# Macaron layer on eight cores: expert weights, biases, copies and small TensorE units issued at other places

## What was changed

- Stage A: the first four weight tiles are issued at once, the others one per batch behind them. The biases come in as one row each and are spread over the partitions by sixteen matmuls with a row of ones, evicted by ScalarE, in every second block from 20 on.
- The table of pages is turned into a row by a matmul with the identity and a VectorE copy, not by way of DRAM.
- First expert stage: the eighteen copies go out one in every three pages; the QK weights are loaded from pages 24 and 44 on.
- Attention: `t2`, `t3`, `rk` and `lg` stand at position 0, in front of `qk`; the statistics and normalizations of the two layer norms lie in other steps, one or two later, and the routing's small parts with them.
- The weights are loaded again from the SyncE queue instead of GpSimd's; the first three pages of the second expert stage are loaded ahead of the meta data.

```diff
@@ fill_units
+        for kind, at in (("t2", -17), ("t3", 12)):
+            if (u - at) % 4 == 0 and 0 <= (u - at) // 4 < NBLK:
+                out.append((u, 0, kind, ((u - at) // 4, 0)))
+        if (u - 31) % 16 == 0 and 0 <= (u - 31) // 16 < NBAT:
+            out.append((u, 0, "rk", (NBAT + (u - 31) // 16, 0)))
+        if (u - 14) % 4 == 0 and 0 <= (u - 14) // 4 < NBLK:
+            out.append((u, 0, "lg", ((u - 14) // 4, 0)))
         if 0 <= g < NBLK // 2:
             out.append((u, 0, "qk", (g, j)))
-        for kind, at in (("t2", -18), ("t3", 11)):
...
-                out.append((u, 1, kind, ((u - at) // 4, 0)))
-        if (u - 29) % 16 == 0 and 0 <= (u - 29) // 16 < NBAT:
-            out.append((u, 1, "rk", (NBAT + (u - 29) // 16, 0)))
-        if (u - 13) % 4 == 0 and 0 <= (u - 13) // 4 < NBLK:
-            out.append((u, 1, "lg", ((u - 13) // 4, 0)))
@@ tensor_program
     def experts(c):
-        q.landed(k.s_tab[2 * c + 1:2 * c + 2], 0)
+        q.wait_ge(k.s_te, c + 1)
+        q.wait_ge(k.s_e, 16 * NBLK * c)
+        t.matmul(k.ps[0:1, 0:128], k.tabcol[:, c:c + 1], k.cb[:, 256:384], start=True, stop=True).then_inc(k.s_tr, 1)
+        q.wait_ge(k.s_tab, c + 1)
...
+    def spread_bias(i):
+        j, at = i // NE, 512 * (i % NE)
+        q.landed(k.s_eb[j:j + 1], 0)
+        q.wait_ge(k.s_be, i - 1)
+        t.matmul(bank(k, 6 + i % 2), k.cb[0:1, 128:256], k.eb[0][j][0:1, at:at + 512], start=True, stop=True).then_inc(k.s_bt, 1)
@@ vector_program
+        if u % 4 == 1:
+            b = (u + 19) // 4
+            if 0 <= b < NBLK:
+                v.drain()
+                stats(1, b, k.x1[:, b % 8, :], u)
...
+        if u % 4 == 2:
+            b = (u - 10) // 4
             route_part(u, "X")
             v.drain()
-            stats(2, (u - 9) // 4, k.x1[:, (u - 9) // 4 % 8, :], u)
...
+            if 0 <= b < NBLK:
+                stats(2, b, k.x1[:, b % 8, :], u)
...
         if (u + 20) % 4 == 0 and 0 <= (u + 20) // 4 < NBLK:
-            first_residual((u + 20) // 4, u)
...
-        if (u + 19) % 4 == 0 and 0 <= (u + 19) // 4 < NBLK:
-            b = (u + 19) // 4
+            first_residual((u + 20) // 4)
+        if (u + 18) % 4 == 0 and 0 <= (u + 18) // 4 < NBLK:
+            b = (u + 18) // 4
...
             norm(1, b, k.xn2[:, b % 2, :], k.x1[:, b % 8, :])
-        if (u - 10) % 4 == 0 and 0 <= (u - 10) // 4 < NBLK:
-            b = (u - 10) // 4
+        if (u - 11) % 4 == 0 and 0 <= (u - 11) // 4 < NBLK:
+            b = (u - 11) // 4
@@ gpsimd_program
-            p.dma_start(k.eb[0][j][:, :], k.eb_d[j:j + 1, :].partition_broadcast(128)).then_inc(k.s_eb[j], 16)
+            p.dma_start(k.eb[0][j][0:1, :], k.eb_d[j:j + 1, :]).then_inc(k.s_eb[j], 16)
...
-    expert_weights(0)
+    for j in range(4):
+        expert_weights(j)
+    expert_biases()
     for m in range(NBAT):
-        if m + 1 < 16:
-            expert_weights(m + 1)
-        if m == 0:
-            expert_biases()
+        if 1 <= m and m + 3 < 16:
+            expert_weights(m + 3)
...
+    q.wait_ge(k.s_xl, 24)
     p.dma_start(k.wqk[:, :, 0:DM], k.wqkv_d[:, :, 0:DM]).then_inc(k.s_wb[0], 16)
+    q.wait_ge(k.s_xl, 44)
     p.dma_start(k.wqk[:, :, DM:2 * DM], k.wqkv_d[:, :, DM:2 * DM]).then_inc(k.s_wb[1], 16)
@@ sync_program
     for i in range(NPAGE):
         page(0, i)
-        if i < 16:
-            q.wait_ge(k.s_wk[i], 16)
-            y.dma_start(k.wkc_d[i], k.wk[0][i][:, :]).then_inc(k.s_wc[i], 16)
+        j = i // 3
+        if i % 3 == 2 and j < 16:
+            q.wait_ge(k.s_wk[j], 16)
+            y.dma_start(k.wkc_d[j], k.wk[0][j][:, :]).then_inc(k.s_wc, 16)
...
+    for i in range(3):
+        page(1, i)
     q.landed_upto(k.s_x2o, NBLK)
...
-    for i in range(NPAGE):
+    for i in range(3, NPAGE):
         page(1, i)
```

More of the change, by code:

```diff
@@ L27 @@
 FAR = 1.0e9
+SPREAD = list(range(20, 20 + 4 * NE, 2))
 LAG = 3
@@ L33 @@
 R_XNA = 12
-U0, U1 = -20, 4 * NBLK + 27
+U0, U1 = -20, 4 * NBLK + 28
 def chunks_of(b):
@@ L48, in fill_units @@
             out.append((u, 0, "t", (old, 0)))
+        for kind, at in (("t2", -17), ("t3", 12)):
[5 more added lines that the diff above has]
+            out.append((u, 0, "lg", ((u - 14) // 4, 0)))
         if 0 <= g < NBLK // 2:
             out.append((u, 0, "qk", (g, j)))
-        for kind, at in (("t2", -18), ("t3", 11)):
-            if (u - at) % 4 == 0 and 0 <= (u - at) // 4 < NBLK:
-                out.append((u, 1, kind, ((u - at) // 4, 0)))
-        if (u - 29) % 16 == 0 and 0 <= (u - 29) // 16 < NBAT:
-            out.append((u, 1, "rk", (NBAT + (u - 29) // 16, 0)))
-        if (u - 13) % 4 == 0 and 0 <= (u - 13) // 4 < NBLK:
-            out.append((u, 1, "lg", ((u - 13) // 4, 0)))
         if 0 <= old < 4 * NBLK:
@@ L76 @@
 PARTS = {p: i for i, p in enumerate(
-    [(26, "P"), (27, "P"), (28, "P"), (28, "X"), (28, "Y"), (30, "P"), (31, "P"), (32, "P"), (32, "X"), (32, "Y"),
-     (33, "P"), (33, "X"), (33, "Y"), (34, "P"), (35, "P"), (36, "P"), (36, "X")])}
+    [(27, "P"), (28, "P"), (29, "P"), (29, "Y"), (30, "P"), (32, "P"), (33, "P"), (33, "Y"), (34, "P"), (34, "X"),
+     (34, "Y"), (35, "P"), (36, "P"), (37, "P"), (37, "Y"), (38, "P"), (38, "X")])}
 UNIT_AT = {(kind, which): i for i, (_, _, kind, which) in enumerate(UNITS)}
@@ L169, in build_nc @@
     k.ebc_d = nc.dram_tensor("ebc", [2, 128, NE * 512], BF16, kind="ExternalOutput").ap()
-    k.tab_d = nc.dram_tensor("tab", [2, 128], U32, kind="ExternalOutput").ap()
     held = []
@@ L198, in build_nc @@
     k.gate = sb("gate", [128, 2, NBLK], F32)
-    k.tabcol = sb("tabcol", [128, 2], U32)
+    k.tabcol = sb("tabcol", [128, 2], BF16)
     k.tabrow = sb("tabrow", [1, 2, 128], U32)
@@ L296, in build_nc @@
     k.s_eb = sems("expert_bias", 2)
+    k.s_bt = sem("bias_spread")
+    k.s_be = sem("bias_spread_out")
     k.s_wk = sems("expert_w", 16)
+    k.s_wl = sem("expert_w_again")
+    k.s_el = sem("expert_bias_again")
     k.s_wb = sems("attn_w", 4)
@@ L306, in build_nc @@
     k.s_ys = sems("ys_out", 3)
-    k.s_tab = sems("tab", 4)
+    k.s_tr = sem("table_turned")
+    k.s_tab = sem("table_row")
     k.s_g = sems("ysg_in", 2)
@@ L314, in build_nc @@
     k.s_mt = sems("meta_in", 3)
-    k.s_wc = sems("expert_copy", 18)
+    k.s_wc = sem("expert_copy")
     k.s_x2g = sems("x2_gathered", 4)
@@ L443, in experts @@
             if i == 0:
-                for j in range(16):
-                    q.wait_ge(k.s_wk[j], 16 * (c + 1))
+                for j in range(16 * (c == 0)):
+                    q.wait_ge(k.s_wk[j], 16)
+                if c:
+                    q.wait_ge(k.s_wl, 256)
             q.wait_ge(k.s_pge, n + 1)
@@ L569, in turn_xa @@
         m.then_inc(k.s_tp, 1)
+    def spread_bias(i):
[3 more added lines that the diff above has]
+        t.matmul(bank(k, 6 + i % 2), k.cb[0:1, 128:256], k.eb[0][j][0:1, at:at + 512], start=True, stop=True).then_inc(k.s_bt, 1)
     for b in range(NBLK + 5):
+        if b in SPREAD:
+            spread_bias(SPREAD.index(b))
         if b >= 8 and b % 4 == 0:
@@ L583, in tensor_program @@
             logits(b - 1, k.xnaT[:, (b - 1) % 2, :, :], logit_cols(m) + NE * j).then_inc(k.s_lg, 1)
+    q.wait_ge(k.s_be, 2 * NE)
     experts(0)
@@ L744, in table @@
         v.tensor_copy(k.tabcol[:, c:c + 1], k.tf[:, :]).then_inc(k.s_te, 1)
+        q.wait_ge(k.s_tr, c + 1)
+        v.tensor_copy(k.tabrow[0:1, c, :], k.ps[0:1, 0:128]).then_inc(k.s_tab, 1)
     offsets = ExpertOffsets(v)
@@ L805, in recip, with first_residual @@
             v.drain()
-    def first_residual(b, u):
+    def first_residual(b):
         q.landed(k.s_g, b)
@@ L812, in first_residual @@
                                op0=ALU.mult, op1=ALU.add).then_inc(k.s_x1, 1)
-        route_part(u, "X")
-        v.drain()
-        stats(1, b, k.x1[:, b % 8, :], u)
     def evict(i):
@@ L859, in evict_all @@
                 evict(i)
[L861 to L865, removed]
     for i in range(5):
@@ L881, in vector_program @@
     table(0)
-    q.landed(k.s_eb[0:1], 0)
-    q.landed(k.s_eb[1:2], 0)
-    q.landed(k.s_tab[1:2], 0)
+    q.wait_ge(k.s_be, 2 * NE)
+    q.wait_ge(k.s_tab, 1)
     for i in range(NPAGE):
@@ L896, in vector_program @@
             v.drain()
-        if (u - 9) % 4 == 0 and 0 <= (u - 9) // 4 < NBLK:
+        if u % 4 == 1:
[3 more added lines that the diff above has]
+                stats(1, b, k.x1[:, b % 8, :], u)
+            elif route_part(u, "Y"):
+                v.drain()
+        if u % 4 == 2:
+            b = (u - 10) // 4
             route_part(u, "X")
             v.drain()
-            stats(2, (u - 9) // 4, k.x1[:, (u - 9) // 4 % 8, :], u)
-        elif u % 4 == 1:
-            alone(u)
+            if 0 <= b < NBLK:
+                stats(2, b, k.x1[:, b % 8, :], u)
+            elif route_part(u, "Y"):
+                v.drain()
         if 0 <= u < 4 * NBLK:
@@ L906, in vector_program @@
         if (u + 20) % 4 == 0 and 0 <= (u + 20) // 4 < NBLK:
```

(156 more changed lines are left out.)

## The computation

```python
def _L0_attn_ref(x, w_qkv, w_proj, b_proj):      # 16 heads of 64, blocks of 128 tokens
    qkv = x @ w_qkv                               # each query block sees its own block and both neighbours
    scores = einsum(q, k over 3 blocks) * D ** -0.5
    scores = where(abs(distance) <= 128 and key in the sequence, scores, -inf)
    return softmax(scores) @ v @ w_proj + b_proj

def _L0_ffn_ref(x, router_w, router_b, expert_w, expert_b):   # 8 experts, top 1
    probs = softmax(xt @ router_w + router_b)
    gate, idx = max(probs), argmax(probs)
    return gate * (xt @ expert_w[idx] + expert_b[idx])

# x: (32, 2048, 1024)
x = x + 0.5 * _L0_ffn_ref(_layernorm(x), ...)
x = x + _L0_attn_ref(_layernorm(x), ...)
x = x + 0.5 * _L0_ffn_ref(_layernorm(x), ...)
```

## Baseline

| | before |
|---|---|
| device time, median of 3 (lowest, highest) | 2835.11 us (2804.1, 3044.22) |
| the profiled execution: its time, its span | 2795.66 us, 2794.1 us |
| cores, shortest to longest span | 2738.5 to 2794.1 us |
| mean granted TensorE clock of that core | 0.962 |
| busy: TensorE, VectorE, ScalarE, GpSimd | 82%, 64%, 46%, 41% |
| DMA moved, mean rate | 315.94 MB, 113 GB/s |
| chain that ended last: TensorE, DMA, VectorE | 57%, 11%, 10% |

### One profiled run, no edit

How to read it: one execution, slowest core, us unless ns; L and a number is a source line. 1 busy time by engine, 2 the same in 40 slices (tenths; PEclk the granted TensorE clock), 3 DMA queues, 4 the chain that set the end, 5 groups by cost and what they waited for, 6 DMA issues and landing times.

```text
span 2794.1 us, 65096 instructions; the slowest of 8 cores (2738.5 to 2794.1 us)
## 1 busy us (share of the span) xinstructions
PE 2277.3 (82%) x20784; PEld 1423.4 (51%) x20784; DVE 1781.9 (64%) x3828; ACT 1294.4 (46%) x3375; POOL 1154.0 (41%) x1532
## 2 busy tenths in 40 slices
PE   1333379996999899989999989899999999639998
PEld 1222135553666565556556656566556656414554
DVE  2666223333677777777777777777778777626775
ACT  4777112221555555555555555555555555302221
POOL 0322100002444545445455455454554554535554
PEclk9999999997999999999999999999999999769999
DMA  7999895446111102111111111111111111757886
GB/s 174 253 264 250 177 303 165 135 134 158 39 47 32 62 32 59 42 54 47 47 47 59 37 59 47 47 54 44 58 47 47 47 39 63 245 118 239 270 273 210
DMA packets 113286, 315.94 MB, mean 113 GB/s; under 512 B 24578, under 2 KB 24964, under 8 KB 105924
## 3 DMA queue, kind: packets, MB, share of 16 engines
q0 software_dynamic: 42048, 152.68, 20.3%
q1 hardware_dynamic: 60692, 140.48, 16.2%
q10 hardware_dynamic: 10224, 18.62, 1.8%
HBM read 214.08 MB, written 125.18 MB: 121 GB/s over the span
## 4 chain that ended last, share of the span: by engine, by line
PE 57%; DMA 11%; DVE 10%; issue 6%; ACT 6%; DVEq 6%; another core or an unknown queue 1%; POOL 1%; ACTq 1%; SPq 0%; POOLq 0%
PE PS L452 15%; PE PS L528 11%; PE PS L534 8%; PE PS L541 4%; DMA xa<-x 4%; PE PS L488 4%; DMA xpg<-xs 4%; PE PT L503 4%; PE PS L480 3%; PE PS L556 3%; ACT p L979 2%; DVE mv L610 2%; DVE x L811 2%; PE PT L430 2%; DVEq L614 2%
## 5 line engine op out<-in xcount | busy, mean ns | idle before, releaser
L1105 POOL TENSOR_SCALAR p<-p,rec 128x384 bf16<-128x384 bf16 (+1 forms) x1024 | 579.9, 582 | 701.3 <-DVE rec L803 699.2
L979 ACT ACTIVATE p<-PS,nmin 128x384 bf16<-128x384 f32 (+1 forms) x1024 | 572.1, 564 | 548.4 <-DVE nmin L796 540.1
L796 DVE TENSOR_REDUCE nmin<-PS 128x2 f32<-128x768 f32 (+1 forms) x512 | 471.2, 920 | 352.4 <-PE PS L488 334.6
L528 PE MATMUL PS<-xnT,wqk 128*128 128x256 bf16 x4096 | 490.6, 273 | 1.1 <-DVE xnT L832 1.1
L528 PEld LDWEIGHTS PS<-xnT,wqk 128*128 128x128 bf16 x4096 | 391.2, 98 | 45.2 <-issue 1.8
L534 PE MATMUL PS<-wv,xnT 128*128 128x512 bf16 x1024 | 266.1, 407 | 76.0 <-ACT kT L997 55.7
L503 PE MATMUL PT<-cb_sb,p 128*128 128x128 bf16 x2944 | 251.3, 221 | 51.6 <-DVE pT L826 22.3
L826 DVE COPY pT<-PT 128x768 bf16<-128x768 bf16 (+1 forms) x512 | 271.8, 531 | 5.9 <-PE PT L503 5.0
L452 PE MATMUL PS<-wl,xlT 128*128 x1136 | 263.4, 386 | 10.2 <-DVE yo L789 8.9
L452 PE MATMUL PS<-wk,xsT 128*128 x1136 | 264.0, 387 | 1.0 <-issue 1.0
L1082 POOL DMA_INDIRECT ysg<-ys,slot x64 | 65.8, 1028 | 468.4 <-DMA ys<-yst 328.3
(11 more groups left out here) (115 smaller groups left out, 3348.3 us busy)
## 6 DMA issues: line engine op xcount, KB each, us to landing
xa<-x SPq DMA_DIRECT2D x64, 512.0 KB
xb<-x SPq DMA_DIRECT2D x64, 512.0 KB
xpg<-xs SPq DMA_DIRECT2D x71, 256.0 KB
ys<-yst ACTq DMA_DIRECT2D x71, 256.0 KB, 2.4
xlg<-xs SPq DMA_DIRECT2D x71, 256.0 KB
wk<-ew POOLq DMA_DIRECT2D x16, 1024.0 KB, 19.3
wkc<-wk SPq DMA_DIRECT2D x16, 1024.0 KB, 19.9
x<-x SPq DMA_DIRECT2D x64, 256.0 KB, 3.4
```

Source lines behind the costliest of these rows:

```text
L528: m = t.matmul(bank(k, out, 256 * a, 256), k.wqk[:, kk, 128 * (f0 + a):128 * (f0 + a + 1)], k.xnT[:, g % 2, kk, :], start=(kk == 0), stop= ...
L796: v.tensor_reduce(k.nmin[:, u % 4, 2 * pair:2 * pair + 2], bass.AP(k.ps, 1024 * pair, [[4096, 128], [512, 2], [1, w]]), axis=AX.X, op=ALU. ...
L979: a.activation(k.p[:, u % 4, w * h:w * (h + 1)], bank(k, h, 0, w), AF.Exp, bias=k.nmin[:, u % 4, h:h + 1], scale=-1.0, accum_out=k.sums[:, ...
L1105: m = p.tensor_scalar(x, x, k.rec[:, u % 4, h:h + 1], 1.0, op0=ALU.mult, op1=ALU.mult)
```

## A guess before measuring

The prediction took TensorE as the bound nearly everywhere behind the first stage, and summed 35 (first expert stage) + 40 (attention) + 8 (before the second expert stage) + 8 (first stage) = 91 us off near 2800 us: 2710 us, range 2655 to 2775 us.

## Measured

New time over old: 0.958, so faster.

The changed kernel takes 2705.26 us (median of 4 runs, 2689.85 to 2716.42), against 2832.64 us before on the same chip (median of 4); the ratio of the comparable runs is 0.958, 95% interval 0.948 to 0.968. Forecast were 2710 us.

What follows compares the result with a forecast made beforehand.

Steps and rivals of the forecast that it cites:

- the bank rotation: Attention: small units in front of QK spare V and projection waits for ScalarE's evictions; 77 us, counted half: 40 us.
- The warning in the prediction: Attention: transposes follow their normalization more closely and QK needs the last bank of the step before, so half is counted.
- First expert stage: First expert stage: spread copies and later QK weights let TensorE pace it from its start; 35 us off.
- Before the second expert stage: Before the second expert stage: three pages loaded ahead of the meta data and no table through DRAM give 8 us.
- Stage A: First stage, DMA share 1.01: 2 MB of spread biases go, of some 69 MB; 8 us off.

## Looking back

### Why the forecast time was right and its largest step wrong

The time was forecast to 5 us (2710 us, measured 2705.26 us), and that is in part luck. The forecast took 91 us off a time near 2800 us; the kernel before had a median of 2832.64 us, and the medians lie 127 us apart. A starting point 33 us too low and a gain 36 us too small cancelled. The terms of the gain missed in both directions. What was said, and what was measured:

**Main cause.** Attention (with its score, QK, V and projection matmuls on TensorE) gave 84 of the 130 us that the median core gained (1797.7 to 1714.0 us), and it did so because VectorE's statistics and normalizations of the two layer norms were moved apart, into other steps of a block. With them (and ScalarE's logarithm and exponential between them) put back, and the small TensorE units (transposes, logits, ranks) left in front of QK, attention took 1798 us, all of the gain lost; with them spread and the units left behind QK it took 1669 us, more gain than the change itself has. A block has four steps. Taking a step from one first row minimum to the next, and adding up VectorE's instructions that start in it, core 0 shows from 1000 to 2000 us:

| us per step | step 0 | step 1 | step 2 | step 3 | block |
|---|---|---|---|---|---|
| before: length (VectorE busy) | 7.4 (7.1) | 7.6 (6.0) | 6.2 (5.6) | 6.6 (4.6) | 27.7 |
| changed | 6.0 (6.1) | 5.6 (5.0) | 7.1 (5.9) | 7.0 (6.4) | 25.6 |
| statistics put back, units in front | 7.9 (7.6) | 5.0 (5.5) | 7.9 (4.4) | 6.3 (4.7) | 27.2 |
| the same, ScalarE's part and the first normalization a step later | 7.8 (7.6) | 4.6 (5.0) | 9.1 (5.0) | 6.4 (4.7) | 27.9 |
| units behind QK, statistics spread | 6.1 (6.0) | 5.6 (5.0) | 6.2 (5.9) | 6.9 (6.3) | 24.8 |

Before, step 0 held the gated residual (1.3 us), two statistics (1.4 us), their aggregate and an eviction of the projection, beside two row minima of 0.95 us and two copies of 0.55 us: VectorE was the bound of that step, while the page of the profile shows it 64% busy over the span. TensorE pays for it in the next step. Counting TensorE's steps from their first score matmul, step 1 had, of TensorE's idle time between 1000 and 2000 us on core 0, 66 of 82 us before and 83 of 93 us with the statistics put back, but 36 of 57 us in the changed kernel and 7 of 22 us with the units behind QK. The way there, by the order of the programs, is row minimum, exponential, and ScalarE's evictions queued behind, for which TensorE then waits; this chain is read from the program and the waits, not tested link by link.

**Attention: the bank rotation.** Units rotate through three PSUM banks, so each waits for the eviction of the unit three before it. The prediction read V's 36.8 us of waiting for ScalarE in 1000 us as a fault of that order and counted 40 us for small units in front of QK. This is the step that failed. With the statistics where they were, the order alone left the median at 1798 us, as before; beside the spread work it costs 45 us (1669 to 1714 us, medians on two chips; every core of the first below every core of the second). With one small unit in front, the bank that QK needs is that of V in the step before, for which it waited 23 us in 1000. The warning in the prediction, that QK needs the last bank of the step before, named the cost and counted it as a discount on a gain. The row of a wait says who came last, ScalarE; it does not say why ScalarE was late.

**Attention: ScalarE's own wait.** ScalarE waited 85 us in 1000 us for the statistics before and not at all after, which looks like the cause. In the kernel with the statistics put back, ScalarE's logarithm and exponential and VectorE's first normalization were moved one step later: that wait was gone, and attention went from 1798 to 1842 us. So removing the wait is not enough. It is no proof that the wait costs nothing, since the same edit put both norms' work for ScalarE in one step and both normalizations of VectorE in another (step 2, 9.1 us in the table instead of 7.9).

**The clock, not in the forecast.** By the clock records of the trace, TensorE ran at the lower of its two levels for 65 to 99 us between 700 and 2250 us on six cores before (cores 2 and 3, with one long stretch of it, 239 us), in 18 to 29 pieces, and for 0 to 14 us after. Before each fall TensorE had been idle for 1.2 to 3.1 us of the last 10, against 0.6 to 0.9 us in 10 on average (cores 0, 1 and 7). With the statistics put back it was 65 to 85 us again. At half the clock, at most half of that is lost, so 33 to 50 us is an upper bound of its part of the 84 us on those six cores; how much it is by itself was not measured. The Trainium skill, in TensorE: Matmul & The Clock Gate, section "A second HAM failure mode: psum-queue depth-cycling", states that small pauses between groups of matmuls that cycle through PSUM banks make the clock swing between its two levels. The trace agrees, with a granted clock of 0.97 before and 1.00 after in attention on core 1.

**First expert stage: right.** 35 us were forecast, from 29 us of idle TensorE at a full DMA share and some 10 us of quicker start (which add up to 39, not 35); 30 and 10 us were measured. With the copies of weights put back in the first 18 pages and the QK weights loaded ahead of them, the stage was 315 us again (before 316, after 287).

**Before the second expert stage: right, too small.** 8 us forecast, 19 us measured: the gap shrank from 37.8 to 19.1 us. In the sum only the loads ahead of the meta data and the table were seen; the reloads of the weights left GpSimd's queue too, and which of these gave the rest was not separated.

**Stage A: wrong sign.** 8 us of gain were forecast from 2 MB less of DMA, since the DMA share was 1.01. It became 6 us longer on the median core and 33 us longer on core 3, the slowest, which is the one that counts. The sixteen bias chunks spread through TensorE and ScalarE were said to take a little; on core 3 seven of them held ScalarE for up to 5.5 us each. With the biases spread by DMA again no core was above 312 us.

**The slowest core: not in the forecast.** The terms add up to -134 us on a median core, and the slowest core gained 99 us, since two cores took 310 us instead of 278 us for the second expert stage and longer for stage A. With the units behind QK, on another chip, it was cores 4 to 7 that took 302 to 318 us there, and on that chip the kernel before too ran longer on cores 4 to 7 (2768 to 2839 us in its seven comparable runs, cores 0 to 3 2735 to 2776 us). So it goes with a die of the chip and not with the code of one core. One trace of it: from 2380 to 2590 us VectorE's adds on cores 2 and 3 waited 31.5 and 20.5 us for releases that the profile puts down to no engine of the core ("remote", as with the late bias copies), on cores 0 and 1 2.7 and 7.1 us, on cores 4 to 7 none. Whether these late releases are the cause, and where they come from, is open.

So the forecast of 91 us met 99 us (slowest core) because attention was undercounted by 44 us, the second start by 11 us and the first expert stage by 5 us, while stage A (14 us off) and the slow cores (some 35 us, not counted) took most of it back.

### What to carry to other kernels

In a software pipeline with in-order engines, add up the work of each engine step by step, not over the span: an engine that is 64% busy on average can be the bound of one step in four, and its lateness appears as another engine's wait for a third one's eviction. When a wait is read off, ask what made the releaser late before the buffers are rotated in another way; moving the wait can leave the time as it was or make it longer, and an edit that moves it should be looked through for what else it puts in the same step. And the time of eight cores is that of the slowest, so a term that differs from core to core is to be read on all of them.

### What the runs showed of the hardware

- A matmul of one row, with a semaphore at its end, started at 240.04 us on core 3, and ScalarE's copy that waits for it alone started at 244.72 us:

```profile
240.04 0.60 PE L587 MATMUL PS<-eb_sb,cb_sb 1*128 1x512 bf16 x1
...
244.72 0.59 ACT L1048 CAST eb_sb<-PS 128x512 bf16<-128x512 f32 x1 [5.22 <-remote]
```

  The same copy started 0.69 us after its matmul whenever another matmul followed within 0.54 us, on every core (8 chunks of 16). Where TensorE had nothing more to do for 4 to 8 us, it was 0.7 to 1.0 us on six cores and up to 4.9 us on cores 2 and 3. In the other five profiles with this spread it was at most 1.0 us on one whole die and up to 5.2 us on cores of the other, which was cores 0 to 3 on one chip and 4 to 7 on another. What holds the semaphore back there is open.
- The first expert stage's pages, copies and stores together moved 219 GB/s per core with TensorE never idle in the stretch, and 285 to 292 GB/s with TensorE idle for 30% of it. In the second expert stage 270 GB/s went along with TensorE never idle (core 1, 2350 to 2600 us).
